# Cached keys turned by VectorE blocks and 16 small DMAs in place of four TensorE transposes

## The chip, the cores and the metric

The kernel runs on one core of a Trainium2 chip. The metric is the time of one execution on the device in microseconds (us), as the median of the runs shown. A profiled execution is a run of its own and gives the rows below.

## What is computed

Two layers of base product plus gated low-rank experts, then attention over a paged cache, then a last layer of the same sort. The change is in the attention alone. Cut to what matters:

```python
q = rope(rmsnorm(x @ Wq.T), pos)        # 8 sequences x 128 tokens, 32 heads of 128
k = rope(rmsnorm(x @ Wk.T), pos)        # 8 key/value heads
v = x @ Wv.T
kc, vc = k_cache[block_table], v_cache[block_table]     # 512 cached keys and values
k_all, v_all = concat([kc, k], 1), concat([vc, v], 1)   # 640 keys
scores = einsum('bqhd,bkhd->bhqk', q, repeat(k_all)) * SCALE
probs = softmax(where(valid, scores, -1e30))
o = einsum('bhqk,bkhd->bqhd', probs, repeat(v_all))
out = einsum('bse,de->bsd', o.reshape(bsz, seqlen, HQ * D), Wo)
```

All is float32. The kernel gets that precision from TensorE by splitting each operand into a float32r part `hi` and a rest `lo`, and by three products (`mm3`, lines 231 to 233).

## The kernel before

The attention runs in 64 steps, one for each pair of key/value head and sequence (four query heads each). `steps()` counts i from 1 to 64, and the loops of all engines are written out by hand in that order, so each engine's row of instructions is fixed and semaphores alone tie the engines to one another. Pass i of the loop computes three things at once:

- for step i: the scores of the four query heads (`scores`), their masked minimum and softmax (`masked_max` on VectorE, `softmax_exp` on ScalarE, `normalise`),
- for step i-1: the probabilities turned on TensorE (`turn_probs`, four 128x128 transposes for each of five key tiles), their split (`hi` on ScalarE, `lo` on VectorE), the product with the values (`values`) and with the output weights (`output_hi`, `output_lo`),
- for step n = i+1: the projections (`project_q`, `project_kv`), the rotation, the turned queries (`turn_q`), the turned cached keys (`turn_cache`, line 1170) and the turned new keys (`turn_new`).

The keys of a step must have the head dimension on the partitions. The 512 cached rows of a step are fetched by GpSimd with four indirect DMAs (`gather`, line 611), 128 rows of keys and values each, into `kv[n % 2]`. GpSimd issues the gather for step m = i+2 in pass i: tiles 0 and 1 after `split_v(i)`, tiles 2 and 3 as the last thing in the pass, after `norm_q(n)`. `turn_cache(n)` stands near the end of pass n-1 on TensorE, waits for all four tiles, and turns them in four transposes into one PSUM bank. ScalarE (`cached_keys`, line 765) copies the bank to `kt_hi`, VectorE (line 964) takes the difference to `kt_lo`. The order at the end of a pass on TensorE is

```python
                values(i, 3)
                values(i, 4)
                if nxt:
                    turn_q(n)
                    turn_cache(n)
                    pe.wait_ge(kv_copied, n + 1)
```

and then `turn_probs(n, 0)`, `output_hi`, `turn_new(n)`, `output_lo`. On VectorE a pass begins with `lo(i, 1)`, `masked_max(i, 0)`, `normalise(i, 0)`, `cos_q(n)`, `lo(i, 2)`. TensorE's `turn_probs(i, 3)` waits for `lo(i, 2)`, since both use one PSUM bank in turn. `split_w` on ScalarE waits at the start of a pass for the last output product of the pass before. SP issues four DMAs a pass (weights, x, rope table, mask).

Of the kernel before, what the change touches and what calls it, by code (L numbers as in the profile page):

```python
# [31 lines left out]
P = 128  # L32
# [35 lines left out]

QUERIES = 5


# [345 lines left out]
def front(nc, t, ps, cst, ones, prob, w_hi, w_lo, first, second_lo, x1_split, rope_tab, mask_tab, att):  # L417

    ident, iota = cst[:, C_ID:C_ID + P], cst[:, C_IOTA:C_IOTA + EXP]
    with ExitStack() as ctx:  # L420
# [59 lines left out]
        for p in range(2):  # L480
            pt_hi[p], pt_lo[p] = keep(f"pt_hi{p}", [P, DM], F32R), keep(f"pt_lo{p}", [P, DM], F32R)

        s_x, s_w, s_small = [sem("x_in0"), sem("x_in1")], [sem("w_in0"), sem("w_in1")], sem("small_in")
# [14 lines left out]
            sem(n) for n in ("lo_done", "kc_lo_done", "kn_lo_done", "maxed", "inverted", "normed", "q_cos", "k_cos",  # L498
                             "k_roped", "o_lo_done", "summed"))

        q_sin, q_roped, k_sin, q_mean, q_rms, k_mean, k_rms, v_lo_done, w_lo_done, rows_done, setup = (
# [28 lines left out]
        def _(sp):  # L530
# [20 lines left out]
            def load_mask(m):  # L551
                sp.dma_start(mask[m % 2][:, :], mask_tab[m % SEQS]).then_inc(mask_in[m % 2], 16)

            load_raw(0)
            for k in range(2):
# [35 lines left out]
            load_w(SEQS)  # L591
            load_w(SEQS + 1)

            for i, cur, nxt in steps():
                if i + SEQS + 1 < CHUNKS:
                    sp.wait_ge(w_lo_done, i + SEQS)
                    load_w(i + SEQS + 1)
                m = i + 2
                if m < STEPS:
                    sp.wait_ge(k_roped, m - 1)  # L600
                    if m >= 4:
                        sp.wait_ge(kv_done, m - 1)
                        load_x(m)
                    load_rope(m)
                if nxt:
                    sp.wait_ge(maxed, 4 * i)
                    load_mask(i + 1)

        @block.gpsimd
        def _(pool):  # L610
# [59 lines left out]
            def kv_free(i):  # L670
                pool.wait_ge(v_lo_done, i + 1)
                pool.wait_ge(kc_turned, i + 1)
                pool.wait_ge(k_roped, i + 1)
# [48 lines left out]
        def _(act):  # L722
# [42 lines left out]
            def cached_keys(n):  # L765
                act.wait_ge(kc_turned, n + 1)
                act.activation(kt_hi[:, 0:CACHE], ps[:, BANK_KC, :], ACT.Copy).then_inc(kc_hi_done, 1)

# [124 lines left out]
        def _(dve):  # L893
# [57 lines left out]
            def rotate_k(n):  # L951
                dve.wait_ge(k_rms, n + 1)
                if n:
# [8 lines left out]
                                         op0=ALU.mult, op1=ALU.add).then_inc(k_roped, 1)  # L962

            def cached_keys(n):
                dve.wait_ge(kc_hi_done, n + 1)
                dve.tensor_tensor(kt_lo[:, 0:CACHE], ps[:, BANK_KC, :], kt_hi[:, 0:CACHE].bitcast(F32), ALU.subtract).then_inc(kc_lo_done, 1)

# [100 lines left out]
            normalise(0, 2)  # L1068
            normalise(0, 3)
            cos_q(1)  # L1070
            rotate_k(1)
# [5 lines left out]
            for i, cur, nxt in steps():  # L1077
                n = i + 1
                lo(i, 1, pt_lo[1][:, :], pt_hi[1][:, :])
                if cur:  # L1080
                    masked_max(i, 0)
# [36 lines left out]
        def _(pe):  # L1118
# [50 lines left out]

            def turn_cache(n):  # L1170
                pe.wait_ge(kv_in[n % 2], (n // 2 + 1) * 16 * KT)
                if n:
                    pe.wait_ge(maxed, 4 * n - 1)
                for j in range(KT):
                    ins = pe.transpose(ps[:, BANK_KC, j * P:j * P + P], kv[n % 2][:, j, 0:P], ident)
                ins.then_inc(kc_turned, 1)
# [66 lines left out]
            turn_q(0)  # L1243
            turn_cache(0)
            part.experts(1, 1, LATE[1])
# [13 lines left out]
            turn_q(1)  # L1259
            turn_cache(1)  # L1260
            pe.wait_ge(wk.bank_free, 15)
# [3 lines left out]
            for i, cur, nxt in steps():  # L1265
# [22 lines left out]
                if nxt:  # L1288
                    turn_q(n)
                    turn_cache(n)  # L1290
                    pe.wait_ge(kv_copied, n + 1)
# [275 lines left out]
```

## Time and profile before

| | us |
|---|---|
| median of 3 runs | 1278.67 |
| lowest and highest run | 1269.03, 1281.44 |
| profiled execution | 1269.7 |
| span of its instructions | 1267.9 |

The profiled execution's own time is 1.8 us more than the span, and lies at the low end of the runs. Of the span some 1100 us are the 64 passes. In the timeline views a start is in microseconds from the start of the span, and the second number is the duration of the group. Matmuls overlap, so what one costs is read from the distance between starts and not from its duration. An entry in square brackets is idle time of the engine before the row, and what ended it.

### The profile page before, as it was taken

The numbers are of one execution on the slowest core, as the hardware profiler recorded it, in microseconds if no ns is written. First come the engines' busy times: TensorE is split into PE (matmuls) and PEld (weight loads), VectorE is DVE, ScalarE is ACT, GpSimd is POOL, SyncE is SP. The second block draws the span as 40 slices with busy tenths as digits, with TensorE's granted clock in tenths as the row PEclk, the third lists the DMA queues.
The fourth block names the chain that finished last, engine by engine and source line by source line (L and its number), as shares of the span: only waits on it lengthen the run. The fifth ranks groups of instructions, "written<-read, shape, count | busy, mean of one in ns | idle before, by whom it ended". The sixth has DMA issues, their size and how long they took to land. (4 is left out here: it accounts for less than half of the span.)

```text
span 1267.9 us, 22288 instructions
## 1 busy us (share of the span) xinstructions
PE 1236.6 (98%) x7280; PEld 1072.1 (85%) x7280; DVE 933.2 (74%) x2078; ACT 842.8 (66%) x2121; POOL 849.0 (67%) x987
## 2 busy tenths in 40 slices
PE   5998999999999999999999999999999999999988
PEld 3777888888888888888888888888888888888867
DVE  6465677777777777777777777777777777777744
ACT  4235677777777777777777777777777777777620
POOL 4465877777777777777777777777777777777312
PEclk9998999999999999999999999999999999999999
DMA  7354333233333323333333333332333333242051
GB/s 269 105 159 152 116 121 118 94 114 117 125 125 117 112 97 117 121 125 123 119 103 102 119 124 125 122 118 93 114 117 125 125 118 112 95 154 76 9 137 67
DMA packets 76803, 149.08 MB, mean 118 GB/s; under 512 B 10768, under 2 KB 31632, under 8 KB 76432
## 3 DMA queue, kind: packets, MB, share of 16 engines
q1 hardware_dynamic: 64400, 114.09, 26.4%
q0 software_dynamic: 12288, 33.57, 8.6%
q8 instruction: 58, 0.95, 0.3%
q14 instruction: 57, 0.47, 0.1%
HBM read 136.61 MB, written 11.01 MB: 116 GB/s over the span
## 5 line engine op out<-in xcount | busy, mean ns | idle before, releaser
L620 POOL DMA_INDIRECT kv<-in_kv,rows x256 | 256.0, 1000 | 68.1 <-issue 50.4
L924 DVE CUSTOM_DVE_ANT_0 prob<-ps,mask,r_q 128x640 f32<-128x640 f32 x256 | 225.1, 880 | 73.6 <-PE ps L233 73.4
L740 ACT ACTIVATE prob<-prob,least 128x640 f32<-128x640 f32 x256 | 211.3, 825 | 99.9 <-DVE least L924 99.9
L736 ACT ACTIVATE pt_hi<-ps 128x512 fp32r<-128x512 f32 x320 | 191.7, 599 | 125.8 <-PE ps L1150 125.8
L914 DVE TENSOR_TENSOR pt_lo<-ps,pt_hi 128x512 fp32r<-128x512 f32 x320 | 220.1, 688 | 58.0 <-ACT pt_hi L736 58.0
L1150 PE MATMUL ps<-cst,prob 128*128 128x128 f32 x1280 | 192.3, 273 | 1.3 <-DVE prob L940 1.0
L1150 PEld LDWEIGHTS ps<-cst,prob 128*128 128x128 f32 x1280 | 157.3, 140 | 36.3 <-issue 1.3
L231 PE MATMUL ps<-kt_hi,qt_hi 128*128 128x320 f32 x512 | 178.4, 349 | 1.7 <-DVE kt_lo L970 1.6
L233 PE MATMUL ps<-w_hi,xs 128*128 128x512 f32 x496 | 167.8, 338 | 0.0
L232 PE MATMUL ps<-w_lo,xs 128*128 128x512 f32 x496 | 167.8, 338 | 0.0
L231 PE MATMUL ps<-w_hi,xs 128*128 128x512 f32 x496 | 167.4, 337 | 0.0
L233 PE MATMUL ps<-kt_hi,qt_lo 128*128 128x320 f32 x512 | 157.6, 308 | 0.0
L232 PE MATMUL ps<-kt_lo,qt_hi 128*128 128x320 f32 x512 | 157.5, 308 | 0.0
L940 DVE TENSOR_SCALAR prob<-prob,inv 128x640 f32<-128x640 f32 x192 | 134.6, 701 | 6.8
L1210 PE MATMUL ps<-pt_lo,v_hi 128*128 128x512 f32 x320 | 126.5, 395 | 0.4 <-DVE pt_lo L914 0.4
L1208 PE MATMUL ps<-pt_hi,v_lo 128*128 128x512 f32 x320 | 125.9, 393 | 0.0
L1207 PE MATMUL ps<-pt_hi,v_hi 128*128 128x512 f32 x320 | 125.9, 393 | 0.0
L1217 PE MATMUL ps<-w_hi,ot_hi 128*128 128x512 f32 x256 | 106.2, 415 | 0.8 <-ACT ot_hi L882 0.8
L667 POOL TENSOR_TENSOR v_lo<-kv,v_hi 128x640 fp32r<-128x640 f32 x64 | 100.3, 1568 | 4.3 <-ACT v_hi L786 4.2
L233 PEld LDWEIGHTS ps<-w_hi,xs 128*128 128x128 f32 x496 | 93.1, 188 | 11.1
L1217 PE MATMUL ps<-w_lo,ot_hi 128*128 128x512 f32 x256 | 101.0, 395 | 0.0
L231 PEld LDWEIGHTS ps<-w_hi,xs 128*128 128x128 f32 x496 | 93.2, 188 | 8.9 <-issue 0.2
(232 smaller groups left out, 2837.4 us busy)
## 6 DMA issues: line engine op xcount, KB each, us to landing
xs<-x_split SPq DMA_DIRECT2D x62, 512.0 KB, 3.8
mask<-mask_tab SPq DMA_DIRECT2D x64, 320.0 KB, 4.8
w_raw<-in_att_w SPq DMA_DIRECT2D x61, 320.0 KB, 2.9
rope<-rope_tab SPq DMA_DIRECT2D x64, 256.0 KB, 4.5
kv<-in_kv,rows POOLq DMA_INDIRECT x256, 2.9
prob<-in_att_w SPq DMA_DIRECT2D x2, 1280.0 KB, 7.5
mask_tab<-mask_part SPq DMA_DIRECT2D x8, 320.0 KB, 2.6
x_half<-in_x SPq DMA_DIRECT2D x2, 1024.0 KB, 8.3
```

The lines of the kernel that those rows point to most:

```text
L231: pe.matmul(out, lhs[0], rhs[0], start=start, stop=False)
L232: pe.matmul(out, lhs[0], rhs[1], start=False, stop=False)
L233: return pe.matmul(out, lhs[1], rhs[0], start=False, stop=stop)
L620: pool.indirect_dma_start(kv[p][:, j, :], None, t["kv"], bass.IndirectOffsetOnAxis(ap=rows[p][:, j:j + 1], axis=0)).then_inc(kv_in[p], 16)
L736: act.activation(out, ps[:, BANK_T + j % 2, :], ACT.Copy).then_inc(hi_done, 1)
L740: act.activation(prob[:, i % 2, h, :], prob[:, i % 2, h, :], ACT.Exp, bias=least[:, h:h + 1], scale=-1.0, accum_out=den[:, h:h + 1]).then_ ...
L914: dve.tensor_tensor(out, ps[:, BANK_T + j % 2, :], hi_part.bitcast(F32), ALU.subtract).then_inc(lo_done, 1)
L924: dve.tensor_tensor_reduce(prob[:, p, h, :].rearrange("p (a k) -> p a k", a=2), ps[:, BANK_S + 2 * (h % 2):BANK_S + 2 * (h % 2) + 2, 0:KEY ...
L940: dve.tensor_scalar(prob[:, p, h, :], prob[:, p, h, :], inv[:, h:h + 1], None, ALU.mult).then_inc(normed, 1)
L1150: ins = pe.transpose(ps[:, bank, n * P:n * P + P], block_ap, ident)
L1210: pe.matmul(out, v_hi[v][:, j, :], p_lo, start=False, stop=(j == KT)).then_inc(pv_done, 1)
L1217: pe.matmul(ps[:, BANK_P, :], ot_hi[:, h * P:h * P + P], part[:, at:at + DM], start=(h == 0 and part is w_hi), stop=False)
```

## The change

From step 1 on (the first step, 0, is left as it was) `turn_cache` is gone from TensorE. In its place:

- `block_keys(n)` on VectorE: one transpose instruction turns 512x128 cached keys within blocks of 32x32, from `kv[n % 2]` to `key_blocks` in SBUF. It waits until all four gathered tiles of step n are there (`kv_in`), and until the DMAs that read `key_blocks` before are done. In the loop it stands behind `lo(i, 1)` and ahead of `masked_max(i, 0)`.
- `move_keys(n)` on SP: 16 DMAs from SBUF to SBUF carry the blocks between groups of 32 partitions, into `keys_raw`. Each moves 32 partitions x 4 pieces x 128 bytes (16 KB). They are the first thing of a pass on SP.
- `cached_keys` on ScalarE and VectorE read `keys_raw` instead of the PSUM bank; ScalarE waits for the 16 DMAs (`keys_in`).
- GpSimd's `kv_free(i)` waits for `block_keys(i)` instead of `turn_cache(i)`.

The row of instructions of VectorE at the start of a pass in the middle of the run, before (line numbers are of the kernel that a fence is of):

```order
L1115 TENSOR_TENSOR att<-ps,att 128x512 [waits summed,o_done]
L914 TENSOR_TENSOR pt_lo<-ps,pt_hi 128x512 [waits hi_done]
L924 ISA prob,least<-ps,mask,r_q 128x640 [waits s_done,expd,q_rms,mask_in1]
L924 ISA least 128x1
L933 RECIPROCAL inv<-den 128x1 [waits normed_1,expd]
L940 TENSOR_SCALAR prob<-prob,inv 128x640 [waits inverted]
L948 TENSOR_TENSOR q_a<-ps,rope 128x512 [waits turned,rope_in0,q_copied]
L914 TENSOR_TENSOR pt_lo<-ps,pt_hi 128x512 [waits hi_done]
```

The same place after the change (`pt_lo` is `lo(i, 1)` and then `lo(i, 2)`, `ISA prob,least` is `masked_max(i, 0)`):

```order
L1151 TENSOR_TENSOR att<-ps,att 128x512 [waits summed,o_done]
L938 TENSOR_TENSOR pt_lo<-ps,pt_hi 128x512 [waits hi_done]
L995 STREAM_TRANSPOSE key_blocks<-kv 128x512 [waits keys_in3,kv_in0]
L948 ISA prob,least<-ps,mask,r_q 128x640 [waits s_done,expd,q_rms,mask_in1]
L948 ISA least 128x1
L957 RECIPROCAL inv<-den 128x1 [waits normed_1,expd]
L964 TENSOR_SCALAR prob<-prob,inv 128x640 [waits inverted]
L972 TENSOR_TENSOR q_a<-ps,rope 128x512 [waits turned,rope_in0,q_copied]
L938 TENSOR_TENSOR pt_lo<-ps,pt_hi 128x512 [waits hi_done]
```

One instruction is new, and it waits for a gather; the rest keeps its order behind it. The end of a pass on TensorE, before (`kv` is the cached keys, `prob` is `turn_probs(n, 0)`):

```order
L1210 MATMUL ps<-pt_lo,v_hi 128x512 [waits lo_done]
L1150 MATMUL ps<-cst,q_a 128x128 [waits lo_done,q_roped]
L1150 MATMUL ps<-cst,q_a 128x128 x3
L1175 MATMUL ps<-cst,kv 128x128 [waits maxed,kv_in0]
L1175 MATMUL ps<-cst,kv 128x128 x3
L1150 MATMUL ps<-cst,prob 128x128 [waits normed_1,normed,lo_done,w_lo_done,kv_copied]
L1150 MATMUL ps<-cst,prob 128x128 x3
L1217 MATMUL ps<-w_hi,ot_hi 128x512 [waits o_hi_done]
```

And after:

```order
L1244 MATMUL ps<-pt_lo,v_hi 128x512 [waits lo_done]
L1186 MATMUL ps<-cst,q_a 128x128 [waits lo_done,q_roped]
L1186 MATMUL ps<-cst,q_a 128x128 x3
L1186 MATMUL ps<-cst,prob 128x128 [waits normed_1,normed,lo_done,w_lo_done,kv_copied]
L1186 MATMUL ps<-cst,prob 128x128 x3
L1251 MATMUL ps<-w_hi,ot_hi 128x512 [waits o_hi_done]
```

The four transposes are gone, and with them TensorE's wait for the gather (`kv_in0`). The diff, without the lines that only declare buffers and semaphores:

```diff
@@ on SP
+            def move_keys(n):
+
+                sp.wait_ge(kc_blocked, n)
+                sp.wait_ge(kc_lo_done, n)
+                for a in range(4):
+                    for c in range(4):
+                        sp.dma_start(keys_raw[c * SQ:(c + 1) * SQ, :].rearrange("p (j a t) -> p j a t", j=KT, a=4)[:, :, a, :],
+                                     key_blocks[a * SQ:(a + 1) * SQ, :, c, :]).then_inc(keys_in[n % 4], 16)
...
             load_w(SEQS + 1)
+            move_keys(1)
 
             for i, cur, nxt in steps():
+                if nxt:
+                    move_keys(i + 1)
                 if i + SEQS + 1 < CHUNKS:
@@ on GpSimd
             def kv_free(i):
                 pool.wait_ge(v_lo_done, i + 1)
-                pool.wait_ge(kc_turned, i + 1)
+                if i:
+                    pool.wait_ge(kc_blocked, i)
+                else:
+                    pool.wait_ge(kc_turned, 1)
                 pool.wait_ge(k_roped, i + 1)
@@ on ScalarE
             def cached_keys(n):
-                act.wait_ge(kc_turned, n + 1)
-                act.activation(kt_hi[:, 0:CACHE], ps[:, BANK_KC, :], ACT.Copy).then_inc(kc_hi_done, 1)
+                if n:
+                    act.wait_ge(keys_in[n % 4], ((n - 1) // 4 + 1) * 16 * 16)
+                    act.wait_ge(s_done, 4 * n)
+                else:
+                    act.wait_ge(kc_turned, 1)
+                act.activation(kt_hi[:, 0:CACHE], keys_raw[:, :] if n else ps[:, BANK_KC, :], ACT.Copy).then_inc(kc_hi_done, 1)
@@ on VectorE
+            def block_keys(n):
+
+                dve.wait_ge(kv_in[n % 2], (n // 2 + 1) * 16 * KT)
+                if n > 1:
+                    dve.wait_ge(keys_in[(n - 1) % 4], ((n - 2) // 4 + 1) * 16 * 16)
+                else:
+                    dve.wait_ge(wk.out_done, 16)
+                dve.transpose(key_blocks, kv[n % 2][:, 0:KT, 0:P].rearrange("p j (c d) -> p j c d", d=SQ)).then_inc(kc_blocked, 1)
+
             def cached_keys(n):
                 dve.wait_ge(kc_hi_done, n + 1)
-                dve.tensor_tensor(kt_lo[:, 0:CACHE], ps[:, BANK_KC, :], kt_hi[:, 0:CACHE].bitcast(F32), ALU.subtract).then_inc(kc_lo_done, 1)
+                dve.tensor_tensor(kt_lo[:, 0:CACHE], keys_raw[:, :] if n else ps[:, BANK_KC, :], kt_hi[:, 0:CACHE].bitcast(F32), ALU.subtract).then_inc(kc_lo_done, 1)
...
             for i, cur, nxt in steps():
                 n = i + 1
                 lo(i, 1, pt_lo[1][:, :], pt_hi[1][:, :])
+                if nxt:
+                    block_keys(n)
                 if cur:
                     masked_max(i, 0)
@@ on TensorE
                 if nxt:
                     turn_q(n)
-                    turn_cache(n)
                     pe.wait_ge(kv_copied, n + 1)
```

## Rows read from the trace of the kernel before

**Rows 1.** The page: busy TensorE, and its granted clock in 40 slices.
```profile
PE 1236.6 (98%) x7280; PEld 1072.1 (85%) x7280; DVE 933.2 (74%) x2078; ACT 842.8 (66%) x2121; POOL 849.0 (67%) x987
...
PEclk9998999999999999999999999999999999999999
```
**Rows 2.** Groups of instructions, 500 to 1100 us: busy, mean ns, idle before.
```profile
L1175 PE MATMUL ps<-cst,kv 128*128 128x128 f32 x143 | 21.5, 273 | 0.0
```
**Rows 3.** Timeline of TensorE, one pass and the start of the next.
```profile
709.05 0.60 PE L1150 MATMUL ps<-cst,prob 128*128 128x128 f32 x4
...
715.87 0.60 PE L1150 MATMUL ps<-cst,prob 128*128 128x128 f32 x4
...
722.42 0.60 PE L1175 MATMUL ps<-cst,kv 128*128 128x128 f32 x4
722.85 0.60 PE L1150 MATMUL ps<-cst,prob 128*128 128x128 f32 x4
723.21 0.48 PE L1217 MATMUL ps<-w_hi,ot_hi 128*128 128x512 f32 x1
...
726.19 0.60 PE L1150 MATMUL ps<-cst,prob 128*128 128x128 f32 x4
```
**Rows 4.** Timeline of ScalarE at the end of the same pass.
```profile
722.18 0.60 ACT L882 ACTIVATE ot_hi<-ps 128x512 fp32r<-128x512 f32 x1
...
723.15 0.60 ACT L767 ACTIVATE kt_hi<-ps 128x512 fp32r<-128x512 f32 x1
```
**Rows 5.** Timeline of VectorE in the same pass.
```profile
710.51 0.69 DVE L914 TENSOR_TENSOR pt_lo<-ps,pt_hi 128x512 fp32r<-128x512 f32 x1 [0.56 <-ACT pt_hi L736]
711.12 0.88 DVE L924 CUSTOM_DVE_ANT_0 prob<-ps,mask,r_q 128x640 f32<-128x640 f32 x1
...
713.19 1.02 DVE L940 TENSOR_SCALAR prob<-prob,inv 128x640 f32<-128x640 f32 x1
...
715.13 0.69 DVE L914 TENSOR_TENSOR pt_lo<-ps,pt_hi 128x512 fp32r<-128x512 f32 x1 [0.32 <-ACT pt_hi L736]
...
720.98 0.55 DVE L940 TENSOR_SCALAR prob<-prob,inv 128x640 f32<-128x640 f32 x1
```
**Rows 6.** Timeline of GpSimd: the last gather of two passes.
```profile
711.29 0.95 POOL L620 DMA_INDIRECT kv<-in_kv,rows  x1 [0.30 <-issue]
...
728.41 0.95 POOL L620 DMA_INDIRECT kv<-in_kv,rows  x1 [0.30 <-issue]
```
**Rows 7.** The gathers alone (line 620, all 256): from issue to landing.
```profile
DMA to landing us min/median/max: 2.7/2.9/5.4
```
**Rows 8.** Timeline of TensorE: two pauses before the steady passes.
```profile
78.62 0.88 PE L285 MATMUL ps<-cst,b_gate_wide 128*128 128x128 f32 x4 [2.27 <-DVE b_gate_wide L407]
...
117.09 0.58 PE L231 MATMUL ps<-w_hi,split_hi 128*128 128x256 f32 x1 [2.60 <-DVE q_a L948]
```
**Rows 9.** Windows around those pauses; last three columns: granted clock, DMA share, GB/s.
```profile
78.00:80.00 2.00, 1.38 (x6) 1.28 (x7) 0.97 (x2) 0.00 (x0) 2.00 (x3) 0.73 0.15 17
...
82.00:84.00 2.00, 2.00 (x10) 1.61 (x9) 0.03 (x1) 0.00 (x0) 2.00 (x2) 0.92 0.59 215
...
116.00:117.00 1.00, 0.00 (x0) 0.00 (x0) 1.00 (x2) 0.13 (x1) 0.79 (x1) 0.73 0.55 177
...
122.00:123.00 1.00, 0.58 (x3) 0.18 (x1) 0.69 (x3) 0.74 (x2) 0.24 (x1) 0.50 0.03 8
123.00:124.00 1.00, 0.48 (x2) 0.29 (x3) 1.00 (x3) 1.00 (x8) 0.00 (x0) 0.85 0.02 8
```
**Rows 10.** Timeline of SP's DMA issues: one of three dimensions, then eight in a row.
```profile
100.37 0.51 SPq L539 DMA_DIRECT2D x_split<-x_half  x1
...
1214.79 7.90 SPq L1339 DMA_DIRECT2D x<-x_split  x8
```
**Rows 11.** DMA issues: count, KB each, median us from issue to landing.
```profile
mask<-mask_tab SPq DMA_DIRECT2D x64, 320.0 KB, 4.8
...
x_split<-split_hi SPq DMA_DIRECT2D x8, 256.0 KB, 2.7
```

More of the change, by code:

```diff
@@ L69 @@
 QUERIES = 5
+SQ = 32
 def build(nc, t):
@@ L481, in front @@
             pt_hi[p], pt_lo[p] = keep(f"pt_hi{p}", [P, DM], F32R), keep(f"pt_lo{p}", [P, DM], F32R)
+        key_blocks = keep("key_blocks", [P, CACHE])[:, :].rearrange("p (j c t) -> p j c t", j=KT, t=SQ)
+        keys_raw = keep("keys_raw", [P, CACHE])
         s_x, s_w, s_small = [sem("x_in0"), sem("x_in1")], [sem("w_in0"), sem("w_in1")], sem("small_in")
@@ L499, in front @@
                              "k_roped", "o_lo_done", "summed"))
+        keys_in, kc_blocked = [sem(f"keys_in{p}") for p in range(4)], sem("kc_blocked")
         q_sin, q_roped, k_sin, q_mean, q_rms, k_mean, k_rms, v_lo_done, w_lo_done, rows_done, setup = (
@@ L1069, in _ @@
             normalise(0, 3)
+            block_keys(1)
             cos_q(1)
@@ L1168, in turn_q, with turn_cache_first @@
                     turn(n - 1, QUERIES, blocks)
[L1170 to L1173, printed above, removed]
+            def turn_cache_first():
+                pe.wait_ge(kv_in[0], 16 * KT)
                 for j in range(KT):
-                    ins = pe.transpose(ps[:, BANK_KC, j * P:j * P + P], kv[n % 2][:, j, 0:P], ident)
+                    ins = pe.transpose(ps[:, BANK_KC, j * P:j * P + P], kv[0][:, j, 0:P], ident)
                 ins.then_inc(kc_turned, 1)
@@ L1243, in _ @@
             turn_q(0)
-            turn_cache(0)
+            turn_cache_first()
             part.experts(1, 1, LATE[1])
@@ L1259, in _ @@
             turn_q(1)
-            turn_cache(1)
             pe.wait_ge(wk.bank_free, 15)
```

## The prediction, written before the changed kernel ran

> **What bounds the kernel now.** I read the page first: TensorE is busy 98% of the span, at nearly full clock [rows 1]. Busy time of overlapping matmuls does not prove a bound, so I then read TensorE's timeline through one pass. The pass from 709.05 to 726.19 takes 17.14 us, and none of its rows carries a bracket, so nothing was waited for [rows 3]. In the groups of the steady stretch the idle time before the transposes is 0.0 as well [rows 2]. TensorE's own work sets the pass. The 64 passes are some 1100 us of the span.
>
> The change adds a wait on another engine, so the next view is VectorE's timeline at the start of a pass, set beside GpSimd's. VectorE starts `lo(i, 1)` at 710.51 and `masked_max(i, 0)` at 711.12 [rows 5]. GpSimd issues the last gather for the next step's keys at 711.29 [rows 6], and gathers land 2.9 us after their issue [rows 7], so at 714.2. Before, the reader of that gather was `turn_cache` at 722.42 [rows 3], 8 us later, and nobody waited. Now the reader is `block_keys`, in the place of the 711.12 row.
>
> **What the change removes.** The four transposes have a mean of 273 ns [rows 2], but that is latency: from their start at 722.42 to the next group at 722.85 is 0.43 us [rows 3]. Four products are worth 0.43 us, not 1.1. Behind them, `output_hi` would start at 722.78 in place of 723.21, and the copy that it waits for, `ot_hi`, starts at 722.18 and takes 0.60 [rows 3, 4], so it ends at 722.78 too. I take 0.03 off for that and call the gain 0.4 us a pass. The bounds are 0.35 and 0.43.
>
> **What it adds on VectorE.** In the clock of the pass shown:
> - VectorE is free for `block_keys` at 711.12 - 0.4 = 710.7. Its chain to there hangs on TensorE's last output product, which now comes 0.4 us earlier.
> - The gather does not come earlier. Its chain goes from `ot_hi` at 722.18 over `kt_hi` at 723.15, the squares of q and `norm_q` to the issue at 728.41 [rows 4, 6], and `ot_hi` waits for the values product, which stands ahead of the removed transposes. So the keys land at 714.2, and VectorE stands idle for 3.5 us.
> - The block transposes are 128x512 float32 in SBUF. No row shows one. The nearest are 0.69 for `pt_lo` (0.6 from start to start) and 0.55 for a 128x640 scalar product, which takes 1.02 while GpSimd works beside it [rows 5]. I take 0.6, between 0.5 and 1.0.
> - From 711.12 to the end of `lo(i, 2)` at 715.82 VectorE needs 4.70 us before [rows 5]. Of that 0.32 was idle time before `lo(i, 2)`, which goes, since ScalarE's part is ready long before. The scalar product at 713.19 took 1.02 beside GpSimd and should take 0.55 when GpSimd waits for the late query copy, 0.47 less. That leaves 3.9 us.
> - So `lo(i, 2)` ends at 714.2 + 0.6 + 3.9 = 718.7. TensorE wants it for `turn_probs(i, 3)` at 715.87 - 0.4 = 715.5 [rows 3]. It stalls 3.2 us.
>
> Queued behind the waiting instruction are `masked_max(i, 0)`, `normalise(i, 0)`, `cos_q(n)` and `lo(i, 2)`. ScalarE waits for the first (its first exponential), and the copy of q and the next `hi` are queued behind that exponential. TensorE waits for the last. After `turn_probs(i, 3)` everything keeps its old distance: TensorE has no slack there to catch up with. The stall comes back in each pass, since the gather is tied to the end of the pass that follows. Per pass: + 3.2 - 0.4 = + 2.8 us. With landings of 2.7 to 3.4 us and the bounds of the transposes it is + 2.4 to + 3.8.
>
> A rule of the Trainium skill, in VectorE: DVE Perf Modes, The three transpose paths, gives 311 ns for one 128x128 bf16 transpose within blocks. By it four would be 1.24 us, as an estimate, and the sum would be 40 us longer over 62 passes than with my 0.6. No row here shows that instruction.
>
> **What it adds in clock.** TensorE paused for 2.27 us before its row at 78.62 and for 2.60 us before that at 117.09 [rows 8]. Around each the granted clock went to half (1.2 in place of 2.4 GHz). In the first the window from 78 to 80 has 0.73 and that from 82 to 84 has 0.92: if only 0.5 and 1.0 occur, half clock lasted from 78.9 to 82.3, 3.4 us. In the second it lasted from 116.5 to 123.3, 6.8 us [rows 9]. At half clock matmuls take twice as long, so the first pause cost 3.4 / 2 = 1.7 us beside itself and the second some 2.7 us (half of the busy time from 117.09 to 122.6). The new pause of 3.2 us is longer than both and comes once a pass. The bounds are 0 and 2.7 us a pass; I take 1.5, near the shorter stretch, with some passes that escape.
>
> **What it adds on SP and the DMA engines.** 16 DMAs a pass, all issued after `block_keys`. A DMA of three dimensions takes SP 0.51 us, and some 0.04 more to the next; eight in a row, each of 512 pieces of 512 bytes, take 7.90 us or 0.99 each [rows 10]. Mine have 128 pieces of 128 bytes. I take 0.55, between 0.4 and 1.0. Landing took 2.7 us for a 256 KB store and up to 4.8 for a load [rows 11]; I take 2.7. Then the keys are there 8.8 + 2.7 = 11.5 us after the blocks. Around the loop: from `kt_hi` to the last gather's issue 728.41 - 723.15 = 5.3 [rows 4, 6], landing 2.9, transposes 0.6, DMAs 11.5, together 20.3 us. The pass by the terms above is 17.14 + 2.8 + 1.5 = 21.4 us. So the DMAs are hidden, by 1.1 us, in what the change itself makes longer; at 17.14 they would not be. SP's four loads now go out behind them, some 9 us later than before, and are wanted in the next pass: hidden. The copy and the difference of the cached keys read SBUF in place of PSUM at about the same cost, behind the same neighbours: nothing.
>
> **The sum.** 62 passes (i from 1 to 62) have a `block_keys`. 62 x (2.8 + 1.5) = 267 us. The profiled execution took 1269.7 us, so 1537 us; that execution lies 9 us under the median of the runs, so I say 1540.
>
> **The rivals.**
> - *The clock holds.* Everything is as above, without the 1.5 us: pass 19.9, where the loop over the DMAs (20.3) takes over. 62 x 3.16 = 196, so 1466 us, or 1443 if the DMAs are faster. For it: the pause is short beside a pass. Against: both earlier pauses of over 2 us brought half clock.
> - *The small transfers become the bound.* If SP or the DMA engines need 0.99 us for each, as in the eight in a row, the loop is 8.8 + 15.8 + 2.7 = 27.3 us, and the time 1270 + 62 x 10.2 = 1900 us. It decides from 0.62 us a DMA. Against it: those eight carried 256 KB each and mine carry 16 KB, and by pieces mine cost a quarter. A middle value of 0.75 gives 23.5 us a pass and 1665 us.
> - *A page's rule for it.* The Trainium skill, DMA: Bandwidth & Descriptors, Rules for kernel authors, says to coalesce small transfers, as under 64 KB one pays mostly overhead. It speaks against 16 transfers of 16 KB and for this rival; its chance is part of that one.
> - *The gather is there in time (faster).* If the last tile lands before VectorE comes to `block_keys`, at 710.7, there is no pause. VectorE has 0.56 us idle before `lo(i, 1)` and 0.32 before `lo(i, 2)` [rows 5], which nearly take in 0.6 us of transposes, and TensorE keeps its 0.4 us: 1270 - 62 x 0.4 = 1245 us. It decides at a landing time of -0.6 us, with the issue at 711.29, against 2.9 measured. It can be only if GpSimd's last gathers move ahead by over 3 us, and nothing in the change moves them.
> - *The stall is partly covered*, by some slack that I have missed: + 0.5 to + 2 us a pass and no loss of clock, 1300 to 1400 us.
>
> That the change does not do what it says can be excluded: the rows of TensorE lack the transposes and those of VectorE and SP have the new ones.
>
> **How the numbers follow.** My forecast (1480 to 1600 us) has a chance of 0.58, the clock that holds 0.15, the transfers as bound or a clock that costs more than 2.5 us a pass (over 1600 us) 0.18, the partly covered stall 0.06. Faster has 0.02 and no difference 0.01. A difference of 1% is about what a measurement of this kernel can tell from none. The range of 1420 to 1670 takes in the clock case and the middle value of the transfer case, and leaves out some 0.15 to 0.2.
>
> **What would show it.** In the profile after: VectorE idle for about 3.5 us ahead of the block transpose, ended by the gather; TensorE idle for about 3 us before one `turn_probs` of each pass, put down to `pt_lo`; a granted clock well under 1 in the steady slices; passes of about 21.4 us; ScalarE's `kt_hi` without a wait for `keys_raw`. Steady passes at 16.8 us would make it wrong altogether; a wait of ScalarE for `keys_raw` would make the transfers the cause; a clock of 1.00 with passes of 20 us would strike the third term alone.

## The result and the profile after

| | us |
|---|---|
| before, median of 4 runs | 1273.85 (1268.21 to 1281.44) |
| after, median of 4 runs | 1552.17 (1547.79 to 1559.79) |
| ratio, 95% interval | 1.2196 (1.2131 to 1.2261) |
| span of the profiled execution, after | 1547.8 (before 1267.9) |

The runs of the kernel before lie in two groups, 1267 to 1270 and 1276 to 1282 us, and its rows are of the lower one, so a difference of some 10 us is taken from rows below and not from medians.

The changed kernel is 22% slower, and the forecast of 1540 us is close. The agreement is partly luck, as the rows show: one part was too large, one should not have been there, and one was missing.

From the page after, busy time and granted clock in 40 slices (to be set beside [rows 1]), and three groups of section 5:

```profile
PE 1337.9 (86%) x7028; PEld 1058.8 (68%) x7028; DVE 965.0 (62%) x2141; ACT 809.3 (52%) x2121; POOL 851.8 (55%) x987
...
PEclk9997999999999999999999999999999999999998
...
L232 PE MATMUL ps<-kt_hi,qt_hi 128*128 128x320 f32 x512 | 189.1, 369 | 93.2 <-DVE kt_lo L1003 44.0
...
L995 DVE STREAM_TRANSPOSE key_blocks<-kv 128x512 f32<-128x512 f32 x63 | 44.8, 711 | 248.7 <-DMA kv<-in_kv,rows 248.7
...
L791 ACT ACTIVATE kt_hi<-keys_raw 128x512 fp32r<-128x512 f32 x63 | 39.8, 632 | 159.5 <-DMA keys_raw<-key_blocks 159.5
```

The second number behind the bar is the mean of one instruction in ns, the last part the idle time of the engine before the group. Three things are to be seen. VectorE stood idle before its new instruction for 248.7 us, 4.0 in each of 62 passes, for the gather. ScalarE stood idle for 159.5 us before `kt_hi`, for the small DMAs; the forecast had this at zero. And over the whole the clock is nearly as full as before (0.977 in place of 0.996), where the forecast had it well down.

Now one round through the new chain, from one `kt_hi` to the next. ScalarE, timeline:

```profile
815.98 0.63 ACT L791 ACTIVATE kt_hi<-keys_raw 128x512 fp32r<-128x512 f32 x1 [1.98 <-DMA keys_raw<-key_blocks]
...
838.26 0.63 ACT L791 ACTIVATE kt_hi<-keys_raw 128x512 fp32r<-128x512 f32 x1 [2.29 <-DMA keys_raw<-key_blocks]
```

GpSimd, the last gather of the pass (before: [rows 6]):

```profile
821.29 0.95 POOL L637 DMA_INDIRECT kv<-in_kv,rows  x1 [0.30 <-issue]
```

VectorE (before: [rows 5]):

```profile
825.29 0.71 DVE L995 STREAM_TRANSPOSE key_blocks<-kv 128x512 f32<-128x512 f32 x1 [5.03 <-DMA kv<-in_kv,rows]
825.92 0.84 DVE L948 CUSTOM_DVE_ANT_0 prob<-ps,mask,r_q 128x640 f32<-128x640 f32 x1
...
829.04 0.68 DVE L938 TENSOR_TENSOR pt_lo<-ps,pt_hi 128x512 fp32r<-128x512 f32 x1
```

SP's DMA issues:

```profile
826.03 10.26 SPq L565 DMA_DIRECT2D keys_raw<-key_blocks  x16
836.33 0.59 SPq L548 DMA_DIRECT2D w_raw<-in_att_w  x1
```

From `kt_hi` at 815.98 to the last gather's issue are 5.31 us, to the blocks 4.00, to SP's first issue 0.74, for the 16 issues 10.26, and to `kt_hi` 1.97: 22.28 us, with no slack anywhere. This pass has the latest gather of all. Over 57 steady rounds the five parts have means of 5.31, 2.93, 0.74, 10.42 and 2.00 us, together 21.40. The gather lands after 2.7 to 3.1 us in all but two of them; what makes rounds of 20.6 to 22.7 us is above all the last part, the landing of the last DMA, with 1.2 to 3.6 us. The loop that the forecast held to be 1.1 us short of the pass is the pass. Its largest piece is not transfer but issue: 16 DMAs at 0.64 us from one to the next.

TensorE in the same pass (before: [rows 3]):

```profile
825.29 0.60 PE L1186 MATMUL ps<-cst,prob 128*128 128x128 f32 x4
826.84 0.41 PE L232 MATMUL ps<-kt_hi,qt_hi 128*128 128x320 f32 x1 [0.95 <-DVE least L948]
...
828.76 0.50 PE L1241 MATMUL ps<-pt_hi,v_hi 128*128 128x512 f32 x1 [0.77 <-ACT pt_hi L756]
...
829.77 0.50 PE L1244 MATMUL ps<-pt_lo,v_hi 128*128 128x512 f32 x1 [0.28 <-DVE pt_lo L938]
...
841.08 0.41 PE L232 MATMUL ps<-kt_hi,qt_hi 128*128 128x320 f32 x1 [0.68 <-DVE kt_lo L1003]
```

The row at 825.29 is `turn_probs(i, 3)`. It runs at the moment at which the block transpose starts, 3.75 us ahead of `lo(i, 2)` at 829.04. So it does not wait for it, though the text ahead of the forecast and the forecast itself said so: the two PSUM banks alternate with the key tile, tile 3 takes the bank of tile 1, and so it waits for `lo(i, 1)`. What waits for VectorE are the next scores (for `least`) and `values(i, 2)` (for `pt_hi` and `pt_lo`). In this pass the idle time comes in pieces under 1 us, one of them (`kt_lo`) handed on from the late keys. Sixteen of the steady passes also have a piece of 1.2 to 2.0 us ahead of the first scores, which by the program's order wait for the late keys. One of them:

```profile
775.93 0.38 PE L232 MATMUL ps<-kt_hi,qt_hi 128*128 128x320 f32 x1 [1.60 <-issue]
```

Windows of 25 us; the last three columns are granted clock, share of DMA time and GB/s:

```profile
775.00:800.00 25.00, 22.13 (x112) 17.82 (x113) 16.49 (x35) 14.97 (x45) 14.81 (x18) 0.93 0.45 141
800.00:825.00 25.00, 22.52 (x123) 18.07 (x122) 13.69 (x30) 11.94 (x32) 15.22 (x18) 1.00 0.34 101
```

Of the 53 such windows from 150 to 1475 us, 11 have 0.93 to 0.95 and the others 0.98 to 1.00. These means hide what narrow windows show, here behind the pause of 1.60 us:

```profile
779.00:781.00 2.00, 2.00 (x6) 1.54 (x6) 0.00 (x0) 0.00 (x0) 1.67 (x3) 0.50 0.20 67
783.00:785.00 2.00, 2.00 (x15) 1.81 (x14) 1.05 (x3) 0.91 (x3) 0.00 (x0) 1.00 0.05 8
```

Each of the 11 holds one stretch at half clock of 3.4 us, as the first one in [rows 9]. Ten of the 11 follow a piece of idle time of 1.2 to 2.0 us, and six more such pieces are followed by none. The stretches cost the pass nothing that can be seen. Where the piece was 1.4 us or longer, the nine passes with half clock have a mean of 22.5 us and the five without it have the same: the loop through the DMAs sets the pass, and TensorE has time to spare.

**Where the 280 us lie.** ScalarE's copy `ot_hi` comes once a step. Its group after, and the same group before, with the first and the last start:

```profile
L906 ACT ACTIVATE ot_hi<-ps x64: 575/577/597, 150.9 to 1479.2; 128x512 fp32r<-128x512 f32 x64
```

```profile
L882 ACT ACTIVATE ot_hi<-ps x64: 597/598/602, 137.6 to 1208.7; 128x512 fp32r<-128x512 f32 x64
```

The 63 intervals take 1328.3 us in place of 1071.1, 257 more; the steady ones have a mean of 21.4 (20.5 to 22.8) in place of 17.1. Ahead of the first copy there are 13.3 us more: in the start-up the chain of gather, blocks and 16 DMAs is passed once with nothing beside it, and TensorE's half clock there lasts 20.5 us in place of 6.8. Behind the last one there are 68.6 us in place of 59.2, 9.4 more, in a stage that the change does not touch; that is taken up with the last two experiments. 257.2 + 13.3 + 9.4 = 279.9.

### The profile page after: what moved, and what is told of

It reads as the page before. It is cut to its first block and busy times, and to the rows that moved or that the text cites. A ratio compares the mean times of both kernels' runs of the same rounds, so it can differ in the third digit from the quotient of the medians.

```text
span 1547.8 us, 22981 instructions
## 1 busy us (share of the span) xinstructions
PE 1337.9 (86%) x7028; PEld 1058.8 (68%) x7028; DVE 965.0 (62%) x2141; ACT 809.3 (52%) x2121; POOL 851.8 (55%) x987
## 5 line engine op out<-in xcount | busy, mean ns | idle before, releaser
L232 PE MATMUL ps<-kt_hi,qt_hi 128*128 128x320 f32 x512 | 189.1, 369 | 93.2 <-DVE kt_lo L1003 44.0
L948 DVE CUSTOM_DVE_ANT_0 prob<-ps,mask,r_q 128x640 f32<-128x640 f32 x256 | 216.8, 865 | 0.2 <-PE ps L234 0.2
L651 POOL TENSOR_TENSOR q_b<-q_raw,rope 128x512 f32<-128x512 f32 x64 | 87.5, 1368 | 218.1 <-ACT q_raw L772 218.1
L995 DVE STREAM_TRANSPOSE key_blocks<-kv 128x512 f32<-128x512 f32 x63 | 44.8, 711 | 248.7 <-DMA kv<-in_kv,rows 248.7
L232 PEld LDWEIGHTS ps<-kt_hi,qt_hi 128*128 128x128 f32 x512 | 96.6, 189 | 140.2 <-DVE kt_lo L1003 61.0
L232 PE MATMUL ps<-w_hi,xs 128*128 128x512 f32 x496 | 179.3, 362 | 1.2 <-DMA xs<-x_split 0.8
L234 PE MATMUL ps<-w_hi,xs 128*128 128x512 f32 x496 | 173.0, 349 | 0.0
L674 POOL TENSOR_SCALAR rms_q<-ssq_q 128x4 f32<-128x4 f32 x64 | 15.0, 235 | 258.5 <-ACT sq L802 258.5
L1244 PE MATMUL ps<-pt_lo,v_hi 128*128 128x512 f32 x320 | 133.0, 416 | 16.9 <-DVE pt_lo L938 16.8
L791 ACT ACTIVATE kt_hi<-keys_raw 128x512 fp32r<-128x512 f32 x63 | 39.8, 632 | 159.5 <-DMA keys_raw<-key_blocks 159.5
L232 PEld LDWEIGHTS ps<-w_hi,xs 128*128 128x128 f32 x496 | 97.6, 197 | 23.2 <-issue 7.1
```

The source lines that it names most:

```text
L232: pe.matmul(out, lhs[0], rhs[0], start=start, stop=False)
L234: return pe.matmul(out, lhs[1], rhs[0], start=False, stop=stop)
L948: dve.tensor_tensor_reduce(prob[:, p, h, :].rearrange("p (a k) -> p a k", a=2), ps[:, BANK_S + 2 * (h % 2):BANK_S + 2 * (h % 2) + 2, 0:KEY ...
L1244: pe.matmul(out, v_hi[v][:, j, :], p_lo, start=False, stop=(j == KT)).then_inc(pv_done, 1)
```

## The experiments

A steady pass is the time from one `ot_hi` copy to the next. All ratios are to the kernel before on the same chip, with their 95% interval. What the experiments are asked: how much is VectorE's wait for the gather, how much the 16 DMAs, is the clock in it, and can both waits be taken away. Their names: e1 and e2 shorten SP's list, e3 has the blocks alone, e4 gathers earlier, e5 does the edits of e1 and e4 together, e6 reorders SP, e7 and e9 carry the blocks in another way, e8 has the DMAs without the reader, e10 and e11 are controls, e12 is about the last layer.

### e1 and e2: 4 or 12 of the 16 DMAs

```diff
-                for a in range(4):
+                for a in range(4 if n == 1 else 1):
                     for c in range(4):
                         sp.dma_start(...)
```

In e2 it is 3 in place of the last 1. The counts that the readers wait for are lowered to match, and 12 or 4 of the 16 groups of blocks are left out from step 2 on.

> The changed kernel with 4 of its 16 key transfers from step 2 on; 12 of the 16 groups of blocks stay old in keys_raw. Theory of the prediction (a stall of 3.2 us of TensorE for lo(i, 2) and half clock for 1.5 us, the transfers hidden): no change, some 1540 us. Theory of the loop (the pass is set by kt_hi, last gather, blocks, 16 issues of 0.64 us on SP and a landing of 2 us, 21.3 us in all): with 4 issues the loop is 13.6 us and no bound; TensorE is, with 17.1 - 0.4 and a stall of about 1.5 us at values(i, 2), full clock: 18.2 us a pass, 1270 + 62 x 1.1 = 1338 us.

> The same with 12 of the 16 transfers from step 2 on; 4 groups of blocks stay old. Theory of the prediction: some 1540 us. Theory of the loop: 21.3 - 4 x 0.64 = 18.7 us a pass, 1270 + 62 x 1.6 = 1370 us. If the transfers cost by another measure than their issue on SP (landing alone), the step from 16 to 12 would be under 1 us a pass, over 1490 us.

Measured: e1 1413.71 us, 1.1107 (1.1032 to 1.1183), passes of 19.1. e2 1417.33 us, 1.1143 (1.1066 to 1.1221), passes of 19.2. ScalarE waits for the keys once in e1, 8.0 us in the start-up, and in e2 14 times more for 8 us in all, in place of 159.5; the clock is 0.988 in both. Taking away four DMAs of 16 gives back 135 us, and taking away eight more gives 4. That is what a loop does that has just dropped out of being the bound: four issues are 4 x 0.64 = 2.6 us, and 21.4 - 2.6 = 18.8 lies under the 19.2 that something else then sets. The DMAs were the bound at 16. The sizes expected by the loop theory were too low: they counted too little for what is left, VectorE's wait for the gather (225.8 us in e1).

### e3: the blocks alone

The kernel before, with `block_keys` at the place that the change gives it, its result unread, the four transposes kept and no DMAs:

```diff
+            def block_keys(n):
+                dve.wait_ge(kv_in[n % 2], (n // 2 + 1) * 16 * KT)
+                if n == 1:
+                    dve.wait_ge(wk.out_done, 16)
+                dve.transpose(key_blocks, kv[n % 2][:, 0:KT, 0:P].rearrange("p j (c d) -> p j c d", d=SQ)).then_inc(kc_blocked, 1)
...
                 lo(i, 1, pt_lo[1][:, :], pt_hi[1][:, :])
+                if nxt:
+                    block_keys(n)
```

> The kernel before with the block transposes on VectorE added at the place of the change, their result unread, TensorE's transposes kept and no transfers. Theory of the prediction: stall 3.2 us plus clock 1.5 us without the gain: 1270 + 62 x 4.7 = 1561 us, or 1468 with full clock. Theory that the stall of TensorE is 1.5 us, at values(i, 2), and the clock stays full: 18.6 us a pass, 1363 us. Beside the run with 4 transfers it should be 62 x 0.4 = 25 us longer, which is the price of the four transposes.

Measured: 1376.21 us, 1.0809 (1.0735 to 1.0884), passes of 18.8, clock 0.995. VectorE's row, and TensorE's only two pauses of that pass:

```profile
813.04 0.71 DVE L973 STREAM_TRANSPOSE key_blocks<-kv 128x512 f32<-128x512 f32 x1 [3.19 <-DMA kv<-in_kv,rows]
```

```profile
816.51 0.50 PE L1221 MATMUL ps<-pt_hi,v_hi 128*128 128x512 f32 x1 [0.18 <-ACT pt_hi L741]
817.52 0.50 PE L1224 MATMUL ps<-pt_lo,v_hi 128*128 128x512 f32 x1 [0.28 <-DVE pt_lo L919]
```

VectorE's wait of 3.2 us is as forecast, and costs a pass 1.7 us and not 3.2: TensorE has other products to do until `values(i, 2)`. The wait alone is worth some 106 of the 280 us. The bracketed pauses of this pass make up only 0.46 of the 1.7 us: the rest shows as matmuls further apart, which no bracket counts. So the 1.7 is taken from the distance of passes.

### e8: the blocks, and the 16 DMAs beside them, unread

e3 with `move_keys` of the change on SP; nobody reads `keys_raw` in place of the PSUM bank. The next block transpose and the next `move_keys` wait until the DMAs have landed.

> The run with the blocks only (TensorE's transposes kept, 1376 us), with all 16 transfers issued beside it and nobody but the next block transpose waiting for them. Theory that their cost is their time to land on a chain that waits: 1376 to 1400 us, since the loads now meet the gathers. Theory that their traffic slows the other DMAs and engines by itself: over 1420 us.

Measured: 1425.97 us, 1.1158 (1.11 to 1.1216), mean pass 19.4 (18.5 to 21.8). From the list of waits:

```profile
PEld ps L232 <- DMA xs<-x_split: 79.2, 54, 3.2
...
PE ps L232 <- DMA xs<-x_split: 65.0, 53, 2.9
```

Of the 50 us over e3, 31 lie in the steady passes, 7 in the start-up and 12 in the last layer (for this one see e12). The 31 go with a step that the forecast had called hidden: SP's load of x is queued behind the 16 issues, and at this pass length it comes too late for the projections. Eight of the passes had a pause of 2.0 to 2.9 us and then a stretch at half clock, and these take 20.9 to 21.8 us, the others at most 20.4; here TensorE has no time to spare. In the changed kernel itself the wait for x is 0.8 us in all, since its passes are 2 us longer. Merely having 16 issues on SP costs something even where nobody reads what they carry. The time is also the one expected (over 1420) if the traffic slows the other engines by itself; this run does not rule that out, and e7, below, speaks against it.

### e10: four DMAs, with TensorE's transposes put back

e1, with `turn_cache(n)` again at its place on TensorE, its result unread.

> The run with 4 transfers (1414 us), with TensorE's four transposes a pass put back and their result unread. Theory that TensorE is off the chain while the blocks wait for the gather (the chain goes over VectorE, ScalarE and GpSimd): same, 1414 us within 5. Theory that TensorE still sets the pass: + 62 x 0.43 = 27 us, 1441 us.

Measured: 1410.95 us, 1.1042 (1.097 to 1.1113), passes of 19.1: the same as e1 within the interval. The work that the change takes from TensorE is worth nothing as long as the wait for the gather is there, since TensorE has idle time to spend on it.

### e4: gathers 2 and 3 ahead of norm_q

All 16 DMAs, but the last two gathers are issued before GpSimd waits for the squares of q:

```diff
-                    norm_q(n)
                 if m < STEPS:
                     ...
+                if nxt:
+                    norm_q(n)
```

> The changed kernel with gathers of tiles 2 and 3 ahead of norm_q in place of behind it, all 16 transfers. Theory of the loop: the blocks no longer wait for the gather but for lo(i, 1), about 4.2 us after kt_hi in place of 8.8, so the loop is 17.2 us and about as long as TensorE's own 17.0: 1265 to 1300 us. Theory that the transfers themselves slow the kernel through the DMA engines (2048 more pieces a pass): much stays, over 1400 us.

Measured: 1400.85 us, 1.1009 (1.0934 to 1.1084), passes of 16.8 to 22.4 with a mean of 18.9. Expected were 1265 to 1300, a miss; the other theory, that the traffic of the transfers slows the kernel, had over 1400 and is left for e7 to decide. GpSimd's last gather, then SP's issues around it, then VectorE:

```profile
812.55 0.95 POOL L637 DMA_INDIRECT kv<-in_kv,rows  x1 [0.31 <-issue]
```

```profile
807.66 2.53 SPq L565 DMA_DIRECT2D keys_raw<-key_blocks  x4
810.24 0.59 SPq L548 DMA_DIRECT2D w_raw<-in_att_w  x1
...
811.87 0.44 SPq L557 DMA_DIRECT2D mask<-mask_tab  x1
818.48 3.82 SPq L565 DMA_DIRECT2D keys_raw<-key_blocks  x6
```

```profile
817.74 0.71 DVE L996 STREAM_TRANSPOSE key_blocks<-kv 128x512 f32<-128x512 f32 x1 [1.43 <-DMA kv<-in_kv,rows]
```

The gather is issued 0.24 us after SP's four loads of the pass, which the 16 DMAs had pushed back, and lands 5.2 us later in place of 2.9. ScalarE still waits 130.3 us for the keys, 60 times. So an earlier gather is half of the answer; the issues keep the loop long and throw the loads against the gather.

### e6: SP's four loads ahead of the 16 DMAs

```diff
-                if nxt:
-                    move_keys(i + 1)
...
+                if nxt:
+                    move_keys(i + 1)
```

The lines left out are the four loads.

> The changed kernel with SP's own four loads ahead of the 16 transfers in a pass. Theory that gathers and loads collide (the loads go out behind the transfers, just ahead of the gathers, and some gathers then land in 4 us in place of 3): the wait of the blocks is near 3.9 us in all passes and their lengths differ by under 0.5 us, but the transfers begin 1.1 us later; about 21.8 us a pass, 1580 us. If the collision costs nothing, 22.3 us a pass and 1615 us.

Measured: 1573.46 us, 1.2311 (1.2246 to 1.2376), passes of 20.8 to 22.8 with a mean of 21.8. The time is the one expected if the loads no longer collide with the gather, but that theory also wanted even gathers and even passes, and the spread is the old one. The agreement in time is not taken as support. The order of SP's list is not what costs the time. The gather lands here after 2.7 to 3.1 us in most passes, as in the changed kernel, so it does not make the spread; there it is the landing of the last of the 16 DMAs. Why that takes 1.2 us in some passes and 3.6 in others stays open.

### e5: early gathers and four DMAs, and e11: early gathers alone

e5 is e4 with the list of e1. e11 is the kernel before with the edit of e4.

> The changed kernel with the gathers of tiles 2 and 3 ahead of norm_q and 4 of the 16 transfers from step 2 on (12 groups of blocks stay old). Both suspected waits are gone or nearly so. Theory that the whole loss is the wait for the gather and the issue of 16 transfers: a steady pass of 17.0 to 17.3 us, and some 10 us more in the first passes, 1270 to 1295 us. Theory that the block transposes themselves, on an engine that ScalarE waits for, cost over 0.5 us a pass: over 1310 us.

> The kernel before with only the gathers of tiles 2 and 3 moved ahead of norm_q. If the run through DRAM gains by TensorE's missing transposes, this does nothing: 1270 to 1280 us, ratio 1.00. If the order of the gathers is what gains, it is near 1255 us.

Measured: e5 1269.81 us, 0.9944 (0.9912 to 0.9977), passes of 16.8; e11 1278.38 us, 1.0006 (0.9971 to 1.0042), passes of 17.1. With both waits gone the pass is 0.34 us shorter than before. That is the gain that the forecast put at 0.4 for the four transposes, and it appears only here; by itself the earlier gather is worth nothing. The two waits are therefore what makes the passes of the changed kernel slow. In the whole time of e5 the gain of 21 us is eaten up outside of the passes, as told at e7.

### e7 and e9: the blocks carried in 5 DMAs

e5 leaves keys out. A complete kernel needs the blocks carried in few issues. In DRAM the blocks can be read back in another order of their dimensions than they were stored. So one DMA stores all blocks there, and four fetch them, each for 32 partitions:

```diff
+            def store_keys(n):
+                sp.wait_ge(kc_blocked, n)
+                sp.dma_start(key_dram[n % 2].rearrange("a s j c t -> (a s) (j c t)"), key_blocks.rearrange("p j c t -> p (j c t)")).then_inc(keys_out[n % 2], 16)
+            def move_keys(n):
+                sp.wait_ge(keys_out[n % 2], ...)
+                sp.wait_ge(kc_lo_done, n)
+                for c in range(4):
+                    sp.dma_start(keys_raw[c * SQ:(c + 1) * SQ, :].rearrange("p (j a t) -> p j a t", j=KT, a=4),
+                                 key_dram[n % 2][:, :, :, c, :].rearrange("a s j t -> s j a t")).then_inc(keys_in[n % 4], 16)
```

SP's order is store, weights, x, the four fetches, rope, mask. The gathers are those of e4. In e9 the first two steps are turned on TensorE as before, so that the start-up does not pass through the new chain.

> The changed kernel with early gathers, and the blocks carried by one store to DRAM and four loads in place of 16 transfers between partitions. Theory of the loop over SP's issues: blocks to keys 8.9 us in place of 12.3, so the loop is under 14 us and TensorE or the chain through VectorE and ScalarE bounds: 17.0 us a pass, 1265 to 1290 us. If 2048 pieces of 128 bytes from DRAM are slow to land (over 7 us), the pass is over 18 us and the time over 1330 us.

> The run through DRAM (1266 us, steady pass 16.8 us), with the keys of steps 1 and 2 turned on TensorE as before, so that the new way begins at step 3. Theory that the new way costs some 10 us in its first passes, where gather and transfers are on the path, and gains 0.34 us in each steady one: 62 x 0.34 = 21 us under the kernel before, 1250 to 1258 us. If the 10 us came from elsewhere, it stays at 1266 us.

Measured: e7 1266.32 us, 0.9908 (0.9886 to 0.9931); e9 1257.55 us, 0.9859 (0.9812 to 0.9906); steady passes of 16.8 in both. By the spans of the profiled executions, 1266.2 and 1257.1 us with 1267.9 before, e7 gains 2 us and e9 11. From e7, SP, VectorE, and the table of DMA issues from 500 to 1000 us (count, KB each, median us from issue to landing):

```profile
809.44 0.32 SPq L563 DMA_DIRECT2D key_dram<-key_blocks  x1
...
811.50 2.60 SPq L569 DMA_DIRECT2D keys_raw<-key_dram  x4
```

```profile
808.70 0.71 DVE L1004 STREAM_TRANSPOSE key_blocks<-kv 128x512 f32<-128x512 f32 x1 [0.25 <-DMA kv<-in_kv,rows]
```

```profile
key_dram<-key_blocks SPq DMA_DIRECT2D x30, 256.0 KB, 2.0
keys_raw<-key_dram SPq DMA_DIRECT2D x120, 64.0 KB, 3.0
```

The way through DRAM moves the bytes twice and lands twice, and is still shorter: from the first issue at 809.44 to the last landing some 811.50 + 2.60 + 3.0 = 817.1, or 7.7 us, against 10.26 + 1.97 = 12.2 for the 16 direct ones. VectorE's wait is down to 0.25 us. The four fetches have 2048 pieces of 128 bytes a pass, as many as the 16 direct DMAs, and with the store the DMA queues move more than in the changed kernel (182 MB in place of 166). So the traffic by itself does not make e4 and the changed kernel slow. The Trainium skill says in DMA: Bandwidth & Descriptors, Rules for kernel authors, to coalesce many small transfers into a large one; the runs agree: with the same early gathers, 1401 us with 16 transfers of 16 KB (e4) and 1266 with one of 256 and four of 64 (e7).

The steady gain does not reach the whole time of e7: its 63 intervals take 24 us less than before, but its first `ot_hi` is at 147.9 in place of 137.6, 10 us later, and its last layer takes 11 us longer. In e9 the first `ot_hi` is at 136.3, 11.6 us sooner than in e7; some 2.3 us more in the intervals leave the 9 us between the two.

### e12: the last layer

The tail behind the last `ot_hi` takes 71.0 us in e9, as 68.6 in the changed kernel, and 59.2 before. The stage has the same code in all of them. VectorE in the changed kernel, in the chain of small instructions on `ghid`, and GpSimd's only large one there:

```profile
1503.15 0.42 DVE L1440 TENSOR_TENSOR ghid<-ghid,small 128x256 f32<-128x256 f32 x1
1503.61 8.78 DVE L1441 TENSOR_SCALAR ghid<-ghid 128x256 f32<-128x256 f32 x1
```

```profile
1503.29 8.94 POOL L1384 TENSOR_TENSOR x<-x,prob 128x4096 f32<-128x4096 f32 x1 [1.09 <-DMA prob<-x_split]
```

And before, where GpSimd's begins behind VectorE's chain:

```profile
1233.63 0.29 DVE L1409 TENSOR_SCALAR ghid<-ghid 128x256 f32<-128x256 f32 x1
```

```profile
1234.26 8.96 POOL L1352 TENSOR_TENSOR x<-x,prob 128x4096 f32<-128x4096 f32 x1 [2.04 <-DMA prob<-x_split]
```

The same instruction takes 0.29 us or 8.78. GpSimd's starts when its last load of x has landed; before, that was 0.3 us after VectorE was through. e12 is e9 with one more wait, which keeps it there by order:

```diff
             pool.tensor_tensor(st[:, 2, :], st[:, 1, :], st[:, 3, :], ALU.pow).then_inc(std_ready, 1)
+            pool.wait_ge(hid_ready, 1)
             pool.wait_ge(s_x1, 16 * 2 * SEQS)
             pool.tensor_tensor(x1[:, :, :], x1[:, :, :], x1_lo, ALU.add).then_inc(x1_ready, 1)
```

> e9_bounce_late with one edit in the last layer: GpSimd's large add (x + prob, 128x4096) also waits for VectorE's ghid to be ready, so that it can't start beside the chain of small VectorE instructions on ghid. Theory (GpSimd holds VectorE): in e9_bounce_late VectorE's TENSOR_TENSOR on ghid took 8.91 us from 1210.03, until GpSimd's add (1209.85 to 1218.66) was done, against 0.42 of the same instruction before; now it takes 0.42 again, the stretch from the last ot_hi to the end goes from 71.0 back to about 60 to 62 us, and the time from 1257.6 to about 1247 to 1249 (0.975 to 0.979 of the kernel before). Rival (the slow instruction has another cause in the last layer, as a late DMA or the clock): the instruction or its neighbour stays at about 8.8 us or the add merely moves behind it and is waited for later; the time stays at 1257 +-2 or rises.

Measured: 1247.46 us (1246.95 to 1255.53, 6 runs), 0.9808 (0.9761 to 0.9855); the profiled execution's span is 1246.0 against 1257.1 of e9. In e12:

```profile
1211.58 0.43 DVE L1453 TENSOR_TENSOR ghid<-ghid,small 128x256 f32<-128x256 f32 x1
1212.04 0.29 DVE L1454 TENSOR_SCALAR ghid<-ghid 128x256 f32<-128x256 f32 x1
```

```profile
1212.41 8.95 POOL L1397 TENSOR_TENSOR x<-x,prob 128x4096 f32<-128x4096 f32 x1 [1.78 <-DVE ghid L1454]
```

The last `ot_hi` is at 1187.6, so the tail is 58.4 us, 12.6 less. VectorE's instruction accounts for 8.5 of it. Most of the rest fits the clock: in e9 TensorE was idle for 9.3 of the 10 us from 1210 to 1220, while VectorE held back `ghid`, and the clock was 0.72 from 1210 to 1220 and 0.67 from 1220 to 1230, where e12 has 1.00 throughout. The intervals of the ratios of e9 and e12 overlap; the rows and the two spans do not leave it open. It is the best version found: 1.9% faster than the kernel before by the ratio, with an interval of 1.5 to 2.4%, and 1.7% by the spans of the profiled executions (1246.0 and 1267.9).

## Why the forecast was right in sum and wrong in its terms

- **VectorE would wait for the gather, 3.5 us a pass: right.** 3.2 in the row of e3, 4.0 on the mean in the changed kernel, though the gather lands 2.9 us after its issue there too. The block transpose took 0.71 us beside the 0.6 that was taken and the bounds of 0.5 to 1.0. The Trainium skill's VectorE: DVE Perf Modes, The three transpose paths, gives 311 ns for one 128x128 in bf16 and so, as an estimate, 1.24 us for four. The measured 128x512 in float32 is 0.71.
- **TensorE would stall 3.2 us, at `turn_probs(i, 3)`: wrong.** This step failed on a reading of the code, of which PSUM bank tile 3 takes, and the text ahead of the forecast has the same error. The products that wait come later, and e3 has the price: 1.7 us a pass.
- **The clock would take 1.5 us a pass: wrong.** Of its bounds, 0 to 2.7, the lower one held in e3 (no half clock in its steady passes). In the changed kernel half clock came in 11 passes, 3.4 us each time. Had each cost TensorE half of that, it would be 11 x 1.7 = 19 us over the whole, or 0.3 us a pass; set beside like passes without it, they cost nothing. The step took one pause of 3.2 us in every pass, longer than the two earlier ones of 2.3 and 2.6; the real idle time, 2.6 us a pass on the mean, came in several pieces, and the longest was 2.0. It also took for granted that the pass goes with TensorE, where the loop through the DMAs sets it.
- **The 16 DMAs would be hidden by 1.1 us: wrong.** SP needs 0.64 us from one to the next and not 0.55, so 10.3 us in place of 8.8, and 10.4 on the mean. The forecast named 0.62 as the point from which the loop decides, and the measured value is beyond it. That loop was also compared with a pass that was made too long by the two terms above: beside a pass of 19.1 it would not have been hidden at 0.55 either, since 20.3 is more. So the rival of the small transfers is the one that came true, in a mild form: not at 0.99 us a DMA and 1900 us, but at 0.64, where its time is near the forecast's. The landing, 2.0 us on the mean, was less than the 2.7 taken; the gather's was 2.9, as taken. The loop is 21.4 us in place of 20.3.
- **The four transposes would give 0.4 us: right as a size, wrong as a term here.** It is 0.34 us in e5, e7 and e9, which e11 shows not to come from the earlier gather, and nothing while the gather is waited for (e10).
- **The sum.** Forecast per pass -0.4 + 3.2 + 1.5 = 4.3. Measured by steps: 1.7 for the wait for the gather (e3), some 0.3 more in e1 and e2, whose source no run isolates, and 2.2 for the loop through the issues (e2 to the changed kernel): 4.2 to 4.3. The errors of the stall and of the clock and the missed loop cancel. A further 23 us lie outside of the steady passes, in the start-up and in the last layer, where the forecast had put nothing.
- **SP's loads behind the DMAs would be hidden: true of the changed kernel only.** e8 shows up to 31 us for it as soon as the pass is shorter.
- **What would show it right or wrong.** Of the five signs that were named, the wait of VectorE and the pass of 21.4 us appeared; TensorE's long pause, the low clock and `kt_hi` without a wait did not. The sentence that a wait of ScalarE for `keys_raw` would make the transfers the cause is what decided.

## What to carry to other kernels

When work moves from one engine to another and to DMAs, draw the whole loop from one pass to the next, with the issue time of each DMA in it, and compare it with the shortest pass that the rest allows, and not with a pass that the change is thought to lengthen anyway. Sixteen small DMAs on one queue are first of all 16 issues in a row; five larger ones by way of DRAM beat them here by 4.5 us. The place at which a wait stands costs only what the consumers behind it lack in slack, so find the first product that truly needs the late value before putting a price on it.

## What was not expected of the hardware

- **GpSimd can hold VectorE for the whole length of an instruction.** In the changed kernel a VectorE instruction of 0.29 us took 8.78, until GpSimd's add of 128x4096, started 0.32 us ahead of it, was done; in e9 it was a `TENSOR_TENSOR` with two inputs in SBUF, usually 0.42 us, that took 8.91. The Trainium skill, SBUF — State Buffer, SBUF: two separate sides, says that the two engines share a pair of ports as an exclusive lock, and that whichever starts first has it for its whole instruction. It names for this VectorE instructions in a two-port mode, or with two SBUF inputs beside a GpSimd instruction that reads SBUF. The rows agree, for the second kind in e9; which mode the `TENSOR_SCALAR` of the changed kernel ran in no row tells. e12 shows that the wait and what follows it cost 10 to 13 us here (medians 10.1, spans 11.1, tails 12.6), depending on whether a load lands some 1 us earlier or later.
- **An SP DMA of 32 partitions x 4 pieces x 128 bytes costs 0.60 us to issue and 0.64 to the next**, more than the 0.51 of the three-dimensional one in [rows 10], though it carries 16 KB. The contiguous 256 KB store of e7 costs 0.32. The time to issue does not follow the bytes.
- **Pauses that add up to more than 2 us in a pass need not bring half clock.** In the changed kernel TensorE idled 1.9 to 4.2 us in each steady pass. Passes whose longest pause was under 1 us kept 1.00, but for one; ten of the sixteen with one of 1.2 to 2.0 us fell to half clock behind it for 3.4 us. In e8 all eight stretches came behind a pause of 2.0 to 2.9 us, and in the start-up the pauses were 2.27 and 2.60 us [rows 8, 9]. What a stretch costs hangs on what sets the pass: nothing in the changed kernel, over 1 us in e8.
